# Expert numbers loaded into VectorE's registers one iteration ahead, behind the weight copies

### What is the reference?

```
x = x + attention(layernorm(x))
x = x + sum over the best 2 experts of gate * (relu(n @ w1[e] + b1[e]) @ w2[e] + b2[e])   # n = layernorm(x)
x = x + linear_attention(layernorm(x))
x = x + p * (relu(n @ W1[e] + b1[e]) @ W2[e] + b2[e])                                     # best expert e, its probability p
```

### What was edited?

`copy_w` no longer loads the expert numbers itself. A new function `experts_of(i)` loads them, and `copy_w` gets them as an argument. In both loops the numbers for the next iteration's copies are loaded directly behind this iteration's copies and are held in registers (`following`) over this iteration's bookkeeping and the next iteration's take_y and take_go. For the first two iterations of each mixture the loads stay where they were, directly ahead of the copies. The numbers for the third (iterations 2 and 38) are loaded ahead of the loop; those of 38 come directly behind the copies of 37, ahead of slot 16. The number of loads and of copies is the same.

```diff
-            def copy_w(i):
-                es = [nc.vector.value_load(tidx[0:1, 0, i * 2 + s:i * 2 + s + 1], min_val=0, max_val=E - 1) for s in range(2)]
+            def experts_of(i):
+                return [nc.vector.value_load(tidx[0:1, 0, i * 2 + s:i * 2 + s + 1], min_val=0, max_val=E - 1) for s in range(2)]
+
+            def copy_w(i, es):
                 if i >= 4:
                     dve.wait_ge(y_ready, i - 3)
                 for s in range(2):
...
             dve.wait_ge(t["packs_loaded"], 32)
-            copy_w(0)
+            copy_w(0, experts_of(0))
             late_scales()
-            copy_w(1)
+            copy_w(1, experts_of(1))
             late_rows()
+            following = experts_of(2)
             for i in range(NI1 + 2):
                 if i >= 2:
                     take_y(i - 2)
                 if 0 <= i - 1 < NI1:
                     take_go(i - 1)
                 if i + 2 < NI1:
-                    copy_w(i + 2)
+                    copy_w(i + 2, following)
+                if i + 3 < NI1:
+                    following = experts_of(i + 3)
                 first_work(i)
...
                     dve.wait_ge(t["packs_loaded"], 64)
-                    copy_w(NI1)
-                    copy_w(NI1 + 1)
+                    copy_w(NI1, experts_of(NI1))
+                    copy_w(NI1 + 1, experts_of(NI1 + 1))
+                    following = experts_of(NI1 + 2)
             for i in range(NI2 + 2):
...
                 if i + 2 < NI2:
-                    copy_w(NI1 + i + 2)
+                    copy_w(NI1 + i + 2, following)
+                if i + 3 < NI2:
+                    following = experts_of(NI1 + i + 3)
                 second_work(i)
```

### Where does the old version spend its time?

How to read it: one execution, slowest core, us unless ns; L and a number is a source line. 1 busy time by engine, 2 the same in 40 slices (tenths; PEclk the granted TensorE clock), 3 DMA queues, 4 the chain that set the end, 5 groups by cost and what they waited for, 6 DMA issues and landing times.

```text
span 637.9 us, 15190 instructions
## 1 busy us (share of the span) xinstructions
PE 531.2 (83%) x4931; PEld 439.4 (69%) x4931; DVE 462.6 (73%) x1320; ACT 350.4 (55%) x894; POOL 340.5 (53%) x459
## 2 busy tenths in 40 slices
PE   3189998999999999886398989999995563879995
PEld 2146666676667666664297989999894452769995
DVE  5476777977998799765477586555789887686662
ACT  2014556655565546554164766666865665736762
POOL 2104444444457744674663777777863744455655
PEclk9999999999999999996699999999998778879999
DMA  6563444445444444408231322322783112444320
GB/s 166 112 147 78 102 103 104 101 100 104 100 105 125 125 101 101 100 27 305 69 93 48 94 84 81 97 80 82 208 320 84 67 51 84 132 140 138 101 77 18
DMA packets 59531, 69.44 MB, mean 109 GB/s; under 512 B 9241, under 2 KB 50657, under 8 KB 57148
## 3 DMA queue, kind: packets, MB, share of 16 engines
q1 hardware_dynamic: 51744, 53.01, 32.8%
q0 software_dynamic: 7168, 14.77, 6.9%
q10 hardware_dynamic: 540, 0.69, 0.6%
HBM read 45.31 MB, written 23.67 MB: 108 GB/s over the span
## 4 chain that ended last, share of the span: by engine, by line
DVE 16%; PE 14%; issue 8%; POOL 7%; DVEq 3%; ACT 2%; DMA 1%; SPq 0%; POOLq 0%; ACTq 0%
POOL expert_rows L1278 6%; PE y_ps_e L1862 6%; PE h_ps_e L1850 6%; DVEq L1409 3%; DVE wb_e L1413 3%; DVE x L1486 1%; POOL expert_queues L1130 1%; DVE stats L1490 1%; DVE yt_e L1419 1%; PE xT_ps_e L1838 1%; DVE xn_e L1515 1%; ACT hT_e L1696 1%; DVE mean L1500 1%; PE h_ps_e L1919 1%; ACT L1711 1%
## 5 line engine op out<-in xcount | busy, mean ns | idle before, releaser
L616 DVE TENSOR_REDUCE mx<-max_ps 128x2 f32<-128x512 f32 (+1 forms) x192 | 128.3, 687 | 50.7 <-PE max_ps L277 48.7
L1696 ACT ACTIVATE hT_e<-h_ps_e,wb_e 128x128 f32<-128x128 f32 x448 | 122.0, 387 | 29.2 <-PE h_ps_e L1850 27.8
L457 ACT ACTIVATE pT<-sc_ps 128x1536 f32<-128x1536 f32 x64 | 92.8, 1451 | 77.4 <-PE sc_ps L305 77.0
L1413 DVE COPY wb_e<-wpack 128x1156 f32 x112 | 84.0, 791 | 50.9 <-issue 36.8
L1850 PE MATMUL h_ps_e<-xT_e,wb_e 128*128 128x128 f32 x896 | 115.3, 284 | 2.0 <-ACT hT_e L1696 1.1
L1862 PE MATMUL y_ps_e<-wb_e,hT_e 128*128 128x128 f32 x896 | 111.4, 278 | 6.5 <-DVE yt_e L1426 4.7
L1850 PEld LDWEIGHTS h_ps_e<-xT_e,wb_e 128*128 128x128 f32 x896 | 109.7, 200 | 3.6 <-ACT xT_e L1687 1.7
L1862 PEld LDWEIGHTS y_ps_e<-wb_e,hT_e 128*128 128x128 f32 x896 | 106.5, 195 | 7.1 <-DVE yt_e L1426 4.9
L1278 POOL DMA_INDIRECT expert_rows<-yt_e,go_e x72 | 79.3, 1101 | 33.2 <-issue 18.8
L862 POOL TENSOR_TENSOR turn<-eps 128x1 f32<-128x1 f32 x64 | 12.5, 196 | 143.9 <-ACT pT L457 143.8
L58 POOL DMA_INDIRECT expert_queues<-rxr,rseats x64 | 65.7, 1027 | 26.8 <-issue 17.1
(11 more groups left out here) (283 smaller groups left out, 924.4 us busy)
## 6 DMA issues: line engine op xcount, KB each, us to landing
wpack<-in_wpack SPq DMA_DIRECT2D x2, 4112.0 KB, 15.1
parts_scratch<-parts SPq DMA_DIRECT2D x16, 384.0 KB, 3.0
xt_e<-expert_queues SPq DMA_DIRECT2D x40, 129.0 KB
xt_e<-expert_queues SPq DMA_DIRECT2D x72, 64.5 KB
wpack<-parts_scratch SPq DMA_DIRECT2D x24, 192.0 KB
kst<-parts_scratch SPq DMA_DIRECT2D x24, 192.0 KB
qst<-parts_scratch SPq DMA_DIRECT2D x72, 64.0 KB
wpack<-parts_scratch SPq DMA_DIRECT2D x63, 64.0 KB
```

The lines of the kernel that those rows point to most:

```text
L457: nc.scalar.activation(pT[u][:], sc_ps[:].rearrange("p a s -> p (a s)"), ACT.Exp, scale=float(DH) ** -0.5).then_inc(probs_ready, 1)
L616: nc.vector.reduce_max(mx[:, s, h0:h0 + n], max_ps[:, (k + 1) % 2, :].rearrange("p (h k) -> p h k", h=n), axis=AX.X).then_inc(unit_reduced, 1)
L1413: nc.vector.tensor_copy(wb[i % 4][:, s, :], wpack[:, bass.ds(es[s], 1), :].rearrange("p a f -> p (a f)")).then_inc(w_ready, 1)
L1696: last = nc.scalar.activation(hT[i % 2][:, s, c, :], h_ps[h_bank(i)][:, s, c * RT:(c + 1) * RT], ACT.Relu, bias=wb[i % 4][:, s, FF + c:FF ...
```

### How long did it take before?

| | us |
|---|---|
| median of 3 runs | 640.02 |
| lowest, highest | 639.88, 647.71 |
| the profiled execution | 639.63 |
| its span in the profile | 637.9 |

### Did it help?

The kernel now needs 1.0% less time.

| kernel | median, us | lowest, highest | runs |
|---|---|---|---|
| before | 641.26 | 639.88, 647.71 | 4 |
| changed | 634.52 | 630.05, 636.77 | 4 |

The ratio is 0.9899, with a 95% interval from 0.9863 to 0.9936: about 6.5 us less. The forecast was 634.0 us, and 6.0 us less. The profiled execution of the changed kernel took 636.77 us, its span is 635.0 us.

The account below looks back on a forecast made before the run. The chain of waits was read as running through no single engine; 3.4 + 1.0 + 1.6 = 6.0 us off the profiled 639.63 us gave 633.6, or 634.0 us as median; own range 632 to 636 (0.60), wider range 630.5 to 639.5 us.

Parts of the forecast that it names:

- The step in one iteration: Weight copies on VectorE: gap of 0.8 to 1.2 us falls to 0.1 or 0.2 us, 0.1 us charged behind.
- A: Start of layer one up to 352 us: VectorE's gaps shrink, late scatters start 3.4 us earlier; bounds 0 and 7.5 us.
- The cap by GpSimd: From 352 to 448 us: GpSimd's fixed row of scatters and stores passes on only the earlier start, 3.4 us.
- rival 2: GpSimd's row shortens as VectorE's copies move away, so it does not limit the gain: 10.1 us, 629.9 us; chance 0.08.
- C: 448 to 463 us: three gaps between the additions go, TensorE runs slower after idling; 1.0 us saved, bounds 0 and 2.1.
- From 470 to 540 us: Stretch without loads, said to move as a whole: 0 us.
- E: 550 to 568 us: VectorE's gaps of 1.20 and 0.79 us shrink; 1.6 us saved, bounds 0.8 and 1.9.
- The tail behind 568 us: From 568 us to the end TensorE is full but for the last stores: 0 us saved.
- Rival 1: The gain at the start is taken up on the way, leaving 1.6 to 2.6 us: about 638 us; chance 0.16.
- Rival 4: Loads among copies take 0.6 us each, so a pair sticks out by 0.5 us: 3.1 us saved, 636.9 us; chance 0.04.
- Rival 5: The change does nothing, since the gap is the copies' own addressing; its chance is counted with Rival 1.

Follow-up runs that it names:

- late ones alone: Changed kernel with early loads kept only for the copies of iterations 33 to 55, all others in front of their copies; ratio to before 0.9939.
- the clears: Changed kernel, with GpSimd also clearing an unused 128x512 tile behind its stores of iterations 10 to 17 and waiting each time; 640.96 us, ratio to before 1.0009.
- the addition moved: Changed kernel with GpSimd's first addition made one iteration earlier, in front of two of its stores; ratio to before 0.9909.
- The doubled loads: Changed kernel with the two expert numbers loaded twice behind each pair of copies, the first result unused; 650.98 us, ratio 1.0165.
- no loads: Changed kernel without any loads of expert numbers on VectorE, each tile taking a fixed expert's weights; 631.40 us, ratio 0.9854.

### Why was the prediction right, point by point?

**The step in one iteration** held as put: a load beside a copy takes 0.30 us, the sequencer gets ahead of queued copies, and the gap falls to 0.08 us. I had charged 0.1 us behind each pair. At iteration 3 nothing is seen there, and of the 51 pairs of loads that follow copies only two leave VectorE idle behind them for over 0.1 us, by 0.11 and 0.24 us. Both have a slow load, of 0.45 and 0.49 us; with late ones alone early, the clears or the addition moved it came to up to 0.33 us. This is the second:

```profile
566.92 1.44 DVE L1415 COPY wb_e<-wpack 128x1156 f32 x2
568.59 0.42 DVE L1421 TENSOR_TENSOR yt_e<-y_ps_e,wb_e 128x256 f32<-128x256 f32 x1 [0.24 <-issue]
```

```profile
L1409 DVEq TENSOR_LOAD <-tidx x2: 311/402/494, 567.1 to 567.7; - x2
```

(A third idle time put down to "issue", 1.04 us up to 607.95, is none of the loads': the last check had ended at 606.8, and take_y starts as TensorE's products end.) The doubled loads show the same limit: a pair fits beside 1.44 us of copies and a second pair doesn't.

**A, the start: forecast 3.4 us, measured 2.87 at the late scatters.** TensorE's wait before the rank went as said (0.32 us; I had said under 0.3). The rest is not in the loads: in this execution the mark to the end of `second` of iteration 3 took 28.39 us against 27.83 before. The first matmuls ran slower, at a granted clock of 0.74 over 11.1 us, where the kernel before has 0.82 over the same length:

```profile
320.90:332.00 11.10, 11.10 (x75) 11.03 (x76) 10.68 (x31) 6.34 (x22) 8.74 (x8) 0.74 0.41 103
```

```profile
317.10:328.20 11.10, 10.98 (x79) 10.77 (x80) 9.55 (x28) 6.71 (x24) 8.66 (x8) 0.82 0.44 104
```

With early loads for 3 to 8 alone, whose first matmuls ran at 0.82 too, A is 3.60 us; with the clears it is 3.50 us and with the first addition moved 3.35 us. In these four profiles the late scatters start 8.36 to 8.41 us behind the end of `second` of iteration 3, where the kernel before needs 11.84 us: with the gaps gone TensorE's pace up to there sets A, and its clock with it. The forecast lies among the four.

**The cap by GpSimd** held, and to the tenth: the first addition was to come 132.1 us behind the mark (444.3 less 312.22) and came at 132.19. That is partly luck, since A was 0.5 us smaller and the row of stores 0.4 us shorter than forecast (95.38 against 95.77 us). That TensorE would come several us earlier and then wait for the rows loaded back is seen (6.22 us, and the wait of 2.57 us). That it is GpSimd is shown by the clears, and that the middle iterations are worth nothing by the run that has only them. So rival 2, 629.9 us, a ratio of 0.984 and just outside the interval, falls; what it would have needed, a row that shortens, came to 0.4 us, and to 0.7 and 0.9 us in the runs with early loads for 3 to 8 and for 9 to 32.

**C, forecast 1.0 us:** 0.83 us from the first addition to take_y of 35. Not all of it need be these gaps': with late loads early alone the stretch is 0.7 us shorter than before, but it is also 0.4 us shorter with the first six alone, where the loads of C stand in front as before. The three copies of the earlier trace rows start with at most 0.08 us of idle time in front of them now, and TensorE's first sixteen matmuls behind its wait take 3.25 us, not 1.95: the give-back that was priced in.

**From 470 to 540 us, forecast 0:** 0.54 us less. Whether the change did it is open. Where VectorE does the loads, this stretch (take_y of 35 to the copies of 36) takes either 58.97 to 59.00 us or 58.33 to 58.43 us; the lower value stands in three of the five profiles with the late loads early (58.99 with the addition moved and with the loads doubled) and in none of the others.

**E, forecast 1.6 us:** 0.48 us in this pair of profiles, 1.1 us too little. The gaps went, but TensorE was slow at the head of the second mixture (3.79 and 3.53 us for sixteen matmuls in the rows above, 3.40 and 2.16 before), so take_y of 36 had to wait for it. The other profiles put it closer to the forecast. From take_y of 35 to that of 37, which holds the last stretch and E, the three kernels with loads in front there took 86.34, 87.17 and 87.20 us, the four with one early pair of loads there (clears, late ones alone, addition moved, changed kernel) 84.08, 84.10, 84.81 and 85.31 us: 2.3 us between the means. One profile of either kind would have given anything from 1.0 to 3.1.

**The tail behind 568 us, forecast 0:** 1.5 us less. This step failed; it is the term furthest off. I had read that TensorE is full from there and stopped. But it is full at two speeds. These are TensorE's rows behind its wait before, and the same stretch as a window (columns as in the earlier trace rows):

```profile
568.20 3.78 PE L1862 MATMUL y_ps_e<-wb_e,hT_e 128*128 128x128 f32 x16 [4.71 <-DVE yt_e L1426]
571.77 0.63 PE L1838 MATMUL xT_ps_e<-ident,xt_e 128*128 128x128 f32 x2
572.20 2.68 PE L1850 MATMUL h_ps_e<-xT_e,wb_e 128*128 128x128 f32 x16
```

```profile
568.20:574.70 6.50, 6.50 (x34) 6.50 (x35) 4.74 (x12) 0.97 (x4) 4.26 (x4) 0.58 0.24 76
```

And in the run with early loads for 33 to 55, behind a wait of 3.09 us:

```profile
562.10 3.68 PE L1875 MATMUL y_ps_e<-wb_e,hT_e 128*128 128x128 f32 x16 [3.09 <-DVE yt_e L1431]
565.58 0.42 PE L1851 MATMUL xT_ps_e<-ident,xt_e 128*128 128x128 f32 x2
565.84 1.95 PE L1863 MATMUL h_ps_e<-xT_e,wb_e 128*128 128x128 f32 x16
```

The same 34 matmuls take 6.5 us behind the long wait and 5.5 us behind the short one, at a granted clock of 0.58 and 0.69. Behind them the iterations take 3.79 us each in both, up to the last two. From the start of `second` of 39 to that of 40 the three kernels with loads in front there took 6.52, 6.64 and 6.33 us, those with early loads 5.52, 5.53 and 5.53 us, and the changed kernel, at a clock of 1.00, 3.89 us, of which 1.1 us were lost again to a wait of 0.91 us for rows. The two kernels left over fit: with the loads doubled 6.34 us behind a wait of 5.55 us, with no loads 5.53 us behind 2.33 us. So, the changed kernel's profile aside, this step was 0.8 to 1.1 us shorter behind a wait of 2.3 to 3.1 us than behind one of 4.7 to 5.6 us. From `second` of 39 to the end it is 69.67, 69.80 and 69.48 us against 68.69, 68.68 and 68.78 us. So some 0.9 us of the 1.5 us is common to the runs; the rest goes with the full clock of this one execution. I had priced this very effect for C, from the earlier trace rows, and forgot it where the row stands.

**The sum:** 2.87 + 0.39 + 0.83 + 0.54 + 0.48 + 1.48 = 6.59 us, against 3.4 + 0 + 1.0 + 0 + 1.6 + 0 = 6.0. That the sum agrees within 0.6 us is luck in part: A, C and E came 1.8 us short in this pair of profiles, and three terms put at nothing brought 2.4 us. By the timed runs it is 6.5 us with an interval of about 4 to 9 us. Rival 1 (638 of 640.0, a ratio of 0.997) lies outside the interval: the late scatters were at +36.81, and the gain was handed on. Rival 4, 636.9 us, a ratio of 0.995, lies outside it too, and no load sticks out at iteration 3. Rival 5 falls with the rows of iteration 3 too: the gap was the loads'. The copies' own register work of 0.06 us is part of the 0.08 us left. "DMA: Bandwidth & Descriptors" of the Trainium skill, with its 600 ns for a tensor_load, is not borne out on VectorE here: 112 loads at a median of 0.304 us, also where four stand in a row (0.312). Had it held, each pair would have stuck out by some 0.5 us, as estimated from it in the prediction; only two of 51 do, by 0.11 and 0.24 us, and the slowest single load of the changed kernel took 0.55 us.

### What carries over to other kernels?

The work of VectorE's sequencer cost only what stuck out beside the data path; move it behind an instruction that is queued for at least as long, and add up both (1.26 us of loads beside 1.44 us of copies, here with nothing left over but 0.24 us at a slow load). What is read early must have been written early: here every expert number stands in the table at least one step of the bookkeeping before its early load, which has to be checked in the code before such a move. Before counting such a gap many times over, look for the engine with a fixed row of work behind the first wait that it releases: 24 of 36 iterations gave nothing here, though TensorE was 6 us ahead in between. And where a wait of TensorE shrinks, count the matmuls behind it too, which took 0.8 to 1.1 us less here.

### What did the runs show of the hardware?

The sequencer of VectorE executes loads with their register work while a copy runs and a second one is queued, from 0.1 us after the first copy's start. Four in a row ran on from there without a break, at a median of 0.31 us; single loads took up to 0.55 us in the changed kernel and 0.72 us in the kernel before.

The unchanged attention part is what scatters most: its end lies between 308.3 and 316.0 us in nine profiles, while a stretch behind it (take_y of 35 to that of 37) differs by 0.9 and 1.2 us between kernels that are alike there. A single pair of spans would have told 2.9 us of 6.6.

Behind nearly the same wait TensorE was granted different clocks: 0.69 over the next 5.5 us behind 3.09 us, 1.00 over the next 3.9 us behind 3.00 us:

```profile
566.80:570.70 3.90, 3.88 (x34) 3.88 (x35) 3.47 (x9) 0.97 (x4) 2.25 (x3) 1.00 0.31 105
```

In the latter execution TensorE had been slow at the head of the mixture instead. What decides between the two is open; no run here tries it.
